# TensorE's order within a slot: the first job ahead of the transposes and values of older sets

**Profile.** How to read it: one execution, slowest core, us unless ns; L and a number is a source line. 1 busy time by engine, 2 the same in 40 slices (tenths; PEclk the granted TensorE clock), 3 DMA queues, 4 the chain that set the end, 5 groups by cost and what they waited for, 6 DMA issues and landing times.

```text
span 891.3 us, 18249 instructions
## 1 busy us (share of the span) xinstructions
PE 770.2 (86%) x5922; PEld 669.7 (75%) x5922; DVE 588.7 (66%) x1289; ACT 553.9 (62%) x1274; POOL 471.3 (53%) x444
## 2 busy tenths in 40 slices
PE   5778699799978998899978998989978999889666
PEld 3557577688866896788867886778957888779566
DVE  5577557876667666786667765786676766776444
ACT  3565457667657666686566665776675676776232
POOL 1544324775537654676546754575546764576121
PEclk9899799999989999999988999999998999999778
DMA  6341103200251012300143002400143001400100
GB/s 204 84 105 23 49 2 79 61 2 13 40 116 31 2 25 70 72 2 13 35 90 61 2 14 68 86 1 13 19 98 66 4 15 37 90 2 13 48 1 24
DMA packets 133393, 39.67 MB, mean 45 GB/s; under 512 B 117264, under 2 KB 131488, under 8 KB 133296
## 3 DMA queue, kind: packets, MB, share of 16 engines
q1 hardware_dynamic: 133296, 38.44, 18.9%
HBM read 15.11 MB, written 4.19 MB: 22 GB/s over the span
## 4 chain that ended last, share of the span: by engine, by line
PE 38%; DVE 19%; ACT 16%; issue 15%; POOL 5%; SPq 4%; DMA 2%; DVEq 0%; ACTq 0%; POOLq 0%
PE ring L566 27%; PE ps_s L529 4%; ACT turned L782 4%; DVE nmax L883 3%; ACT prob L756 3%; ACT turned L781 3%; ACT scratch L823 2%; DVE st L928 2%; DVE qrot L1002 2%; PE ps_t L539 2%; DVE p_l L887 2%; DVE xa L948 1%; POOL rstd L1165 1%; DVE osum L898 1%; ACT scratch L807 1%
## 5 line engine op out<-in xcount | busy, mean ns | idle before, releaser
L1139 POOL TENSOR_TENSOR turned<-turned,cs 128x512 f32<-128x512 f32 x160 | 205.9, 1295 | 181.3 <-ACT turned L782 180.6
L756 ACT ACTIVATE prob<-ps_s,nmax 128x128 f32<-128x128 f32 x512 | 146.3, 370 | 113.9 <-DVE nmax L883 113.8
L1002 DVE TENSOR_TENSOR qrot<-ring,cs 128x512 f32<-128x512 f32 x128 | 88.3, 690 | 106.0 <-ACT turned L782 105.7
L781 ACT ACTIVATE turned<-ring 64x512 f32<-64x512 f32 x160 | 95.2, 595 | 100.2 <-PE ring L566 86.7
L529 PE MATMUL ps_s<-kall,qrot 128*128 128x128 f32 x1024 | 143.7, 284 | 0.0
L529 PEld LDWEIGHTS ps_s<-kall,qrot 128*128 128x128 f32 x1024 | 128.3, 195 | 0.5
L1165 POOL TENSOR_TENSOR rstd<-vareps,minus_half 128x2 f32<-128x2 f32 (+1 forms) x56 | 42.1, 752 | 159.2 <-DVE vareps L938 159.2
L566 PE MATMUL ring<-xt_h,wq_h 128*128 128x512 f32 x256 | 115.7, 452 | 8.6 <-DVE xt_l L1022 3.9
L539 PE MATMUL ps_t<-id,prob 128*128 128x128 f32 x512 | 81.8, 284 | 37.9 <-ACT prob L756 37.7
L566 PE MATMUL ring<-xt_l,wq_h 128*128 128x512 f32 x256 | 107.5, 420 | 0.0
L566 PE MATMUL ring<-xt_h,wq_l 128*128 128x512 f32 x256 | 106.8, 417 | 0.0
(11 more groups left out here) (114 smaller groups left out, 1739.4 us busy)
## 6 DMA issues: line engine op xcount, KB each, us to landing
kall<-kall SPq DMA_DIRECT2D x160, 64.0 KB, 2.3
vwin<-vnat SPq DMA_DIRECT2D x144, 38.2 KB, 2.0
xa<-in_L_attn_x SPq DMA_DIRECT2D x8, 512.0 KB, 3.8
scratch<-in_L_attn_x SPq DMA_DIRECT2D x8, 512.0 KB, 3.6
out<-scratch SPq DMA_DIRECT2D x16, 256.0 KB, 2.1
scratch<-in_L_attn_wq SPq DMA_DIRECT2D x4, 512.0 KB, 5.5
oall<-oall SPq DMA_DIRECT2D x14, 128.0 KB, 2.4
cs<-in_tables SPq DMA_DIRECT2D x2, 512.0 KB, 8.2
```

Source lines behind the costliest of these rows:

```text
L756: e = nc.scalar.activation(prob[:, k, :], ps_s[n % 2][:, k, :], ACT.Exp, bias=nmax[:, n % 2, k:k + 1])
L781: nc.scalar.activation(turned[0:64, n % 2, :], ps[64:128, :], ACT.Copy)
L1002: V.tensor_tensor(rotated(n), in_blocks(tile, ring[bank][:, :]), in_blocks(tile, cs[:, (half + label) % 2, 0, :]), ALU.mult).then_inc(take ...
L1139: G.tensor_tensor(turned[:, n % 2, :], turned[:, n % 2, :], cs[:, (half + label) % 2, 1, :], ALU.mult).then_inc(sin_done, 1)
```

**Old kernel.**

- median of 3 runs: 894.02 us (890.78 to 894.36)
- the profiled execution: 893.05 us, its span 891.3 us
- PE, matmuls: 770.2 us busy (86%), granted clock 0.941 of full speed in the mean
- PEld, weight loads: 669.7 us (75%)
- DVE: 588.7 us (66%)
- ACT: 553.9 us (62%)
- POOL: 471.3 us (53%)
- chain that ended last: PE 38%, DVE 19%, ACT 16%, issue 15%, POOL 5%, SPq 4%, DMA 2%

**Task.**

```python
# attention
q = (x @ wq).reshape(B, S, 16, 128); k = (x @ wk).reshape(B, S, 4, 128); v = (x @ wv).reshape(B, S, 4, 16)
q, k = apply_rope(q, cos, sin), apply_rope(k, cos, sin)
scores = einsum("bhqd,bhkd->bhqk", q, repeat(k, 4)) / sqrt(128) + mask
out = einsum("bhqk,bhkd->bhqd", softmax(scores), repeat(v, 4)).reshape(B, S, 256) @ wo
# network
x2 = relu(x1 @ w_up + b_up + x1 @ w_up_lora_a @ w_up_lora_b)
y2 = x2 @ w_down + b_down + x2 @ w_down_lora_a @ w_down_lora_b
# layer
x = x + layernorm(attn(layernorm(x)))
x = x + layernorm(ffn(layernorm(x)))
```

**Modification.** TensorE's order within each slot. Before: scores of set n, transposes of set n-1, values of set n-2, all jobs. After: scores of set n, the first job, transposes of set n-1, values of set n-2, the other jobs. The prologue, the epilogue and the other engines keep their order.

```diff
                 for n in range(SLOTS):
                     scores(c, n, body, half, seq)
+                    for plan in slots[n][:1]:
+                        job(c, plan)
                     if body != FIRST or n >= 1:
                         transposes(c, n - 1, body)
                     if body != FIRST or n >= 2:
                         values(c, n - 2, body, half, seq)
-                    for plan in slots[n]:
+                    for plan in slots[n][1:]:
                         job(c, plan)
```

**Effect.** Run time went up by 3.9%.

The kernel takes 928.13 us (925.94 to 929.17), against 893.24 us of the kernel before measured beside it: a ratio of 1.0386, 95% interval 1.0366 to 1.0407. It is slower by 35 us, far outside the range of the prediction.

The account below looks back on a forecast made before the run. The prediction held that no single engine bounds the kernel where the change acts, though TensorE is busy 86% of the span. It summed 894 + 10 (later ScalarE copies) - 5 (filled exp wait) = 899 us, range 882 to 914.

Parts of the forecast that it names:

- a cost of 10 us: On ScalarE: copies of the first job's results start some 1.4 us later, showing about once in each of seven chunks.
- a refund of 5 us: On TensorE: 5 us counted as gain out of 37.7 us of waiting for exp ahead of the transposes, in 27 places.
- where the price is paid: On ScalarE, in fixed order high halves, exp, copies: copies some 1.4 us later where it waits for TensorE, hidden in TensorE-bound stretches.
- the two places where the prediction looked for the cost: Slots 10 and 11, or the chunk's end: the 1.4 us delay was expected to show at one or the other.
- how often the price is paid: Over the kernel: the 1.4 us delay shows about once in each of seven chunks, 10 us.
- the job for a rotary tile in most slots: On TensorE, between scores and transposes: the job put there is usually a rotary tile's six matmuls, about 1.6 us.

**Why the prediction was wrong.**

A chunk of 512 rows is worked off in 16 slots; the chunks are numbered 0 to 7. Exp n is ScalarE's exp for set n, the one of slot n, and high and low halves are the two parts into which ScalarE and then VectorE copy a set's transposed probabilities.

The forecast was 899 us, slower by about 5 us, from a cost of 10 us (1.4 us in each of seven chunks, for results that ScalarE copies later) and a refund of 5 us (TensorE's wait for exp filled with a job). The kernel became 35 us slower, 928.13 against 893.24 us.

**The main cause** is that the transposes of the older set come behind a job. The change set the slot's first job ahead of both the transposes of the set before and the multiplication with the values. With the transposes back in place and only the values left behind the job, the kernel took 897.0 us beside 893.3 us, so some 31 of the 35 us hang on the transposes and about 4 on the values. ScalarE takes its work in a fixed order: high halves of the transposed set, exp of the next set, then the results of the slot's jobs. ScalarE's wait for transposes went from 39.2 us (49 times) to 188.7 us (85 times), and VectorE's for the high halves from 16.5 to 120.7 us; the copies of jobs that lay finished in PSUM came after. In slot 15, where the first job is a key tile, the tile was ready in PSUM at 559.36 us and its copy began at 562.46, as the high halves ahead of it in the queue had stood 1.77 us for the transposes. That an engine's queue doesn't pass a waiting instruction by is also what the Trainium skill says of ScalarE, VectorE and GpSimd (page "PSUM — Partial Sum Buffer", section "Engine vs sequencer instructions": strict FIFO). The trace agrees: that copy waited 3.1 us behind older instructions though its input was there.

**Right: where the price is paid, and the direction.** The forecast gave a slower kernel a chance of 0.44. The price is paid on ScalarE, and the stretch bound by TensorE hides it: in slots 9 to 14 ScalarE's wait for transposes grew from 18 to 110 us over the kernel, and these slots only from 44.45 to 45.00 us in the mean of chunks 1 to 6. That stretch holds slots 10 and 11, one of the two places where the prediction looked for the cost.

**The step that failed first: how often the price is paid.** The prediction had 1.4 us once in each of seven chunks. The chunk's end did cost 1.43 us in the mean (9.43 to 10.86 us from slot 15 to the next exp 0), but that this is the 1.4 us of the forecast is luck: it is 1.0 us for slot 15 at every chunk end and, behind the odd chunks, another 1.0 us for slot 0. The count was wrong. The cost is paid there and again in slot 4 of the odd chunks, where the job in front waited up to 0.77 us for its own input and held the transposes for that time too. With the first job ahead in slots 0, 4 and 15 alone the kernel was 18.3 us slower than before, with slot 15 alone 7.5 us, and with it ahead in all slots but 0, 4 and 15 it was 14.6 us slower. Of the latter most lies in the chunk with the setup work (+4.0 us) and in the last one (+4.1 us), against 2.6 us in the six chunks between; the prediction counted seven chunks alike. With the whole change chunk 0 grew by 4.6 us, the last by 6.4 us and one between by 3.5 us.

The prediction also took the job for a rotary tile in most slots, six matmuls or 1.6 us. In a middle chunk that is so in 8 of 16 slots; in slot 10 it is 24 matmuls with waits among them, and ScalarE's wait for transposes there is the largest of all slots (31.4 us over the kernel, 2.5 us before).

**The refund didn't come.** The prediction gave 5 us back out of TensorE's 37.7 us of wait for exp. That wait fell by 11 us, but TensorE came sooner to jobs whose inputs were not there: three other waits rose by 19.4 us, against 6.7 us that its wait for moved keys fell. In sum TensorE stood idle for 20.1 us more (121.1 to 141.2 us). A gain did show in one place: with the first job ahead in all slots but 0, 4 and 15, the stretch from exp 3 to exp 8 was 2.4 us shorter in the even chunks (33.0 to 30.6 us) and 0.4 us longer in the odd ones (28.2 to 28.6); with the whole change it is 0.9 us shorter in the even chunks and 2.6 us longer in the odd ones.

**A cost that the prediction left out: TensorE's clock.** Before, slot 7's wait for exp (2.35 us) was followed by the rotary tile and then, with no wait, by the transposes of the network's input. With the tile ahead of the wait, two idle stretches follow one another, 2.46 us for exp and 1.48 us for that input, with transposes and values between them. TensorE in slot 7 of chunk 5, after and then before:

```profile
604.42 0.66 PE L539 MATMUL ps_t<-id,prob 128*128 128x128 f32 x4 [2.46 <-ACT prob L758]
...
606.76 2.32 PE L622 MATMUL ring<-id,scratch 128*128 128x128 f32 x8 [1.48 <-ACT scratch L825]
```

```profile
584.00 0.66 PE L539 MATMUL ps_t<-id,prob 128*128 128x128 f32 x4 [2.35 <-ACT prob L756]
```

Windows over slots 7 and 8, after (us, busy, granted clock of full speed, DMA share, GB/s; slot 8 begins at 609.41):

```profile
599.34:604.42 5.08, 2.63 (x23) 1.00 0.00 0
604.42:609.41 4.99, 3.09 (x21) 0.58 0.01 3
609.41:611.27 1.86, 1.86 (x11) 0.50 0.00 0
611.27:616.67 5.40, 5.40 (x45) 0.93 0.01 3
```

and before (slot 8 begins at 588.98):

```profile
584.00:588.98 4.98, 4.70 (x26) 0.66 0.01 3
588.98:590.05 1.07, 1.07 (x10) 1.00 0.00 0
590.05:595.30 5.25, 5.23 (x44) 1.00 0.01 3
```

Mask and scores of slot 8 took 1.86 us at 0.50 of full speed, the level of 1.2 GHz, and 1.07 us at 1.00, that of 2.4 GHz. The clock fell before the change too, behind the one wait (0.66 in the rest of slot 7), but was back at 1.00 in slot 8. Slot 8 had 1.00 in each of chunks 1 to 6 before and 0.72 to 0.91 after. From exp 8 to slot 9 it is 2.45 us where slot 7 is changed and slot 4 not, 1.78 us before. Over the kernel TensorE's busy time rose from 770.2 to 783.0 us at the same 5922 matmuls. The clock is a follow-up cost, not the main one: with slots 0, 4 and 15 alone changed the busy time was 766.4 us, below that of before, and the kernel still 18.3 us slower; with all the others changed it was 774.4 us, 4.2 us above, and the kernel 14.6 us slower. The Trainium skill (page "TensorE: Matmul & The Clock Gate", section "What's actually happening") has the same two levels, and the lower one follows on idle time; the trace agrees, since the low stretch stands behind those two waits.

**What stays open.** How much of the 35 us goes to the clock was not measured by a run of its own; the growth of the busy time, 12.8 us, gives its order as an estimate. How the 11 us of the first and last chunk divide is read from slot lengths alone. Why the gain between exp 3 and exp 8 falls to the even chunks is not shown; in them TensorE's wait for moved keys at slot 4 shrank from 2.6 to 4.0 us to 0.4 to 0.5 us. Putting exp ahead of the high halves, with a second tile of probabilities, was to free exp from the late transposes; it made the kernel 88 us slower on the old order, as VectorE then waited for ScalarE in every slot (221.8 us in 127 waits), and so it tells nothing about the change.

**What to carry to other kernels.**

Before filling an engine's wait with other work, ask which engine waits for what stands behind that work, and what else stands behind it in that engine's queue: 0.44 us of transposes held high halves, exp and copies on two engines. The filler should be a job whose inputs are surely there and whose consumer comes after the consumers of what it delays; here it costs little in slots 9 to 14, which TensorE bounds (0.55 us a chunk), and fails at chunk ends, where TensorE hands over to ScalarE and VectorE, and in slot 4 of the odd chunks, where the filler itself has to wait. Don't price a wait by its length: three fifths of ScalarE's 150 us of new wait lie in those slots. Sum such a cost over every handover in the loop, with the first and the last pass by themselves, not once per pass.

**What was not expected of the hardware.**

Idle time of TensorE has a price beyond itself when an order gathers it: with the same matmuls, but one rotary tile no longer between the wait for exp and the network's transposes, the clock was still at 0.50 in slot 8, where mask and scores took 1.86 us instead of 1.07 us and the first two of the six matmuls behind them took 0.77 and 0.48 us instead of 0.47 and 0.39 us. Before the change one wait of 2.35 us had lowered the clock as well, but slot 8 ran at 1.00.
